# Key statistics of chunks 3 and 4 by VectorE from natural-layout tokens, instead of deviations on TensorE and squares on ScalarE

## The diff under test

For chunks 3 and 4 (the keys in slots 1024 to 2047) VectorE computes mean and variance with bn_stats and bn_aggr, as it does for the queries, from a second copy of these tokens, loaded in natural layout (512 KB, one DMA more, issued ahead of `three` and of the experts' weights). The tasks dev:3 and dev:4 leave TensorE's and ScalarE's lists. The statistics run where var:3 and var:4 stand in VectorE's list; all other orders stay. The second layer norm's statistics move to other slots of their buffers. `NCH` is 5, `CT` is 4, `NA` is 2.

```diff
--- before.py
+++ after.py
@@ -80,6 +80,8 @@
 LAST_CHUNKS = [q for q, m in enumerate(MAXES) if m[4]]
 MAX_END = [sum(m[0] <= f for m in MAXES) for f in range(len(PHASES))]
 
+NATURAL = 3
+SECOND = NA + (NCH - NATURAL) * CT
 NPROB = 16
 RING = 7
 WARM = 12
@@ -125,8 +127,8 @@
 
 IN_ACC = ("av", "sdown", "combine")
 PE_ORDER = """
-dev:1@6 center@0 K:0@6 K:1@0 dev:2@1 K:2@6 rows:0,0@2 rows:0,1@3 rows:0,2@1 dev:3@4 rows:0,3@3 K:3@5 rows:1,0@2 rows:1,1@0 rows:1,2@1 rows:1,3@3
-max:0@2 max:1@0 max:2@6 V:1@1 dev:4@2 rows:2,0@0 V:2@3 max:3@6 max:4@4 rows:2,1@0 max:5@1 rows:2,2@6 rows:2,3@2 max:6@0 max:7@4 max:8@1 max:9@6 V:3@5
+dev:1@6 center@0 K:0@6 K:1@0 dev:2@1 K:2@6 rows:0,0@2 rows:0,1@3 rows:0,2@1 rows:0,3@3 K:3@5 rows:1,0@2 rows:1,1@0 rows:1,2@1 rows:1,3@3
+max:0@2 max:1@0 max:2@6 V:1@1 rows:2,0@0 V:2@3 max:3@6 max:4@4 rows:2,1@0 max:5@1 rows:2,2@6 rows:2,3@2 max:6@0 max:7@4 max:8@1 max:9@6 V:3@5
...
@@ -149,7 +151,7 @@
...
 """
 ACT_ORDER = """
-dev:1 center hi:0 dev:2 hi:1 rows:0,0 dev:3 rows:0,3 rows:1,0 rows:1,1 rows:1,2 hi:2 rows:1,3 V:1 rows:2,0 dev:4 rows:2,1 rows:2,2 V:2 hi:3 rows:2,3
+dev:1 center hi:0 dev:2 hi:1 rows:0,0 rows:0,3 rows:1,0 rows:1,1 rows:1,2 hi:2 rows:1,3 V:1 rows:2,0 rows:2,1 rows:2,2 V:2 hi:3 rows:2,3
...
@@ -226,7 +228,7 @@
 USE, BEFORE = ring_uses()
 
 
-def layer(nc, xq_in, xT_in, one_in, two_in, three_in, ew_in, maxima, out):
+def layer(nc, xq_in, xT_in, one_in, two_in, three_in, xk_in, ew_in, maxima, out):
     with ExitStack() as ctx:
         def sb(name, shape, dt, to=ctx):
             return to.enter_context(nc.sbuf_tensor(name, shape, dt))
@@ -241,8 +243,8 @@
         masked = sb("masked", [P, 2, CW], F32)
         mhalf = sb("mhalf", [P, CT], F32)
         veps = sb("veps", [P, NT + 2 * NA], F32)
-        stats = sb("stats", [P, 2 * NA, 6], F32)
-        mv = sb("mv", [P, 2 * NA, 2], F32)
+        stats = sb("stats", [P, SECOND + NA, 6], F32)
+        mv = sb("mv", [P, SECOND + NA, 2], F32)
         rstd = sb("rstd", [P, NT + 2 * NA], F32)
         meansq = sb("meansq", [P, NT + NA], F32)
         centre = sb("centre", [P, P], F32)
@@ -292,6 +294,7 @@
         roped = sb("roped", [P, 2, CW], F32, prepared)
         preq = sb("preq", [P, NA, NH, ROWS], F32R, prepared)
         prek = sb("prek", [P, 2, CT, NH, ROWS], F32R, prepared)
+        xk = sb("xk", [P, (NCH - NATURAL) * CT, D], F32, prepared)
         prepared.close()
         ssg = sb("ssg", [P, NA, CW], F32)
         spot = sb("spot", [P, QUARTERS, CW], F32R)
@@ -335,7 +338,7 @@
         acc = ctx.enter_context(nc.psum_tensor("acc", [P, CW], F32))
         ring = ctx.enter_context(nc.psum_tensor("ring", [P, RING, CW], F32))
 
-        names = """w_in wo_in tab_in two_in three_in xq_in id_pool mem_pool zero_pool pad_pool
+        names = """w_in wo_in tab_in two_in three_in xq_in xk_in id_pool mem_pool zero_pool pad_pool
...
             qm_pool pm_dve nm_dve mh_dve mt_dve mt_out
             caus_pool av_pe ot_act rs_dve x2h_act x2l_dve x2l_pool
@@ -494,6 +497,7 @@
                 load_turned(n)
             sp.dma_start(two[:, T_MASK:], two_in[:, T_MASK:]).then_inc(s["two_in"], 16)
             sp.dma_start(one[:, O_WO:], one_in[:, O_WO:]).then_inc(s["wo_in"], 16)
+            sp.dma_start(xk[:], xk_in).then_inc(s["xk_in"], 16)
             sp.dma_start(three[:], three_in).then_inc(s["three_in"], 16)
             for f, n in enumerate(LOADS):
                 if f:
@@ -1057,6 +1061,11 @@
                 statistics(range(NA), [xq[:, t] for t in range(NA)], 0)
 
             def chunk_variance(n):
+                if n >= NATURAL:
+                    first = (n - NATURAL) * CT
+                    dve.wait_ge(s["xk_in"], 16)
+                    statistics(range(NA + first, NA + first + CT), [xk[:, first + t] for t in range(CT)], TILE0[n])
+                    return
                 taken(dve, "dev", n)
...
 
@@ -1149,7 +1158,7 @@
 
             def second_statistics(a):
                 taken(dve, "y", a)
-                statistics([NA + a], [yacc[:, a]], TAIL0 + a)
+                statistics([SECOND + a], [yacc[:, a]], TAIL0 + a)
 
             def second_normalised(a):
                 k = TAIL0 + a
@@ -1157,7 +1166,7 @@
                 if a == 0:
                     written(dve, "rows", NCH - 1, NG - 1)
                     written(dve, "V", NCH - 1)
-                dve.tensor_scalar(x2n[:, a], yacc[:, a], mv[:, NA + a, 0:1], rstd[:, k:k + 1], ALU.subtract, ALU.mult).then_inc(s["xn_dve"], 1)
+                dve.tensor_scalar(x2n[:, a], yacc[:, a], mv[:, SECOND + a, 0:1], rstd[:, k:k + 1], ALU.subtract, ALU.mult).then_inc(s["xn_dve"], 1)
 
             def x2_low(a):
                 dve.wait_ge(s["x2h_act"], a + 1)
@@ -1384,7 +1393,7 @@
 
 def build(nc):
 
-    shapes = dict(xq=(P, NA, D), xT=(P, OWN + S), one=(P, ONE_END), two=(P, TWO_END), three=(P, THREE_END), ew=(P, NX, 3, D))
+    shapes = dict(xq=(P, NA, D), xT=(P, OWN + S), one=(P, ONE_END), two=(P, TWO_END), three=(P, THREE_END), xk=(P, (NCH - NATURAL) * CT, D), ew=(P, NX, 3, D))
...
     args.append(nc.dram_tensor("maxima", (2, P, ROWS), F32, kind="Internal").ap())
     args.append(nc.dram_tensor("out", (P, NA, D), F32, kind="ExternalOutput").ap())
@@ -1437,7 +1446,7 @@
         two = np.concatenate([flat(a) for a in (kcos, ksin, heads, mask, iota, rw, rb)], axis=1)
         in_maps.append({"xq_in": by_tile(x[own]),
...
-                        "two_in": np.ascontiguousarray(two), "three_in": np.ascontiguousarray(three), "ew_in": ew})
+                        "two_in": np.ascontiguousarray(two), "three_in": np.ascontiguousarray(three), "xk_in": by_tile(x[tokens][(NATURAL - 1) * CW:]), "ew_in": ew})
     nc = bacc.Bacc("TRN2", target_bir_lowering=False, num_devices=NCORES)
     build(nc)
     res = run_bass_kernel_spmd(nc, in_maps, core_ids=list(range(NCORES)))
```

## The program it belongs to

```python
def _layernorm(x, axis=-1, eps=1e-05):
    m = jnp.mean(x, axis=axis, keepdims=True)
    v = jnp.var(x, axis=axis, keepdims=True)
    return (x - m) / jnp.sqrt(v + eps)

# in _L0_attn_ref
Q, K, V = (proj(W_Q), proj(W_K), proj(W_V))
cos, sin = _rope_tables(S, D_K)
Q = _apply_rope(Q, cos, sin)
K = _apply_rope(K, cos, sin)
scores = jnp.einsum('bhsd,bhtd->bhst', Q, K) / jnp.sqrt(jnp.float32(D_K))
scores = jnp.where(causal[None, None], scores, -jnp.inf)
attn = jax.nn.softmax(scores, axis=-1)
out = jnp.einsum('bhst,bhtd->bhsd', attn, V)

x = x + _L0_attn_ref(_layernorm(x, axis=-1), W_Q, W_K, W_V, W_O)
x = x + _L0_ffn_ref(_layernorm(x, axis=-1), ...)
```

## Baseline

| | |
|---|---|
| time, median of 3 | 134.04 us (133.63 to 134.2) |
| profiled execution, span of its slowest core (6) | 134.8 us |
| spans of the other cores | 129.7 to 130.8 us |
| busy on core 6: PE, DVE, ACT, POOL | 126.1, 99.9, 84.3, 56.0 us |
| mean granted clock: core 6, the others | 0.987, 1.000 |
| DMA: moved, mean rate | 9.87 MB, 73 GB/s |

### Its profile

How to read it: one execution, slowest core, us unless ns; L and a number is a source line. 1 busy time by engine, 2 the same in 40 slices (tenths; PEclk the granted TensorE clock), 3 DMA queues, 4 the chain that set the end, 5 groups by cost and what they waited for, 6 DMA issues and landing times.

```text
span 134.8 us, 4699 instructions; the slowest of 8 cores (129.7 to 134.8 us)
## 1 busy us (share of the span) xinstructions
PE 126.1 (94%) x1724; PEld 102.4 (76%) x1724; DVE 99.9 (74%) x314; ACT 84.3 (63%) x232; POOL 56.0 (42%) x127
## 2 busy tenths in 40 slices
PE   5979999859989999699999999999999999999993
PEld 5868999637667888578887787777888797678782
DVE  5248999957779999699999989787533788544550
ACT  3138999935593975495689485659850367719420
POOL 7345866715763466004514101439940100089100
PEclk9999999995999999999999999999999999999999
DMA  3999991000000000610940570000000000000000
GB/s 108 191 259 327 339 324 49 4 7 5 0 9 5 6 5 5 194 47 5 309 166 5 165 307 0 10 1 7 0 5 0 5 2 5 0 0 7 0 24 19
DMA packets 4614, 9.87 MB, mean 73 GB/s; under 512 B 1776, under 2 KB 2800, under 8 KB 4592
## 3 DMA queue, kind: packets, MB, share of 16 engines
q1 hardware_dynamic: 4592, 9.57, 22.7%
HBM read 9.31 MB, written 0.26 MB: 71 GB/s over the span
## 4 chain that ended last, share of the span: by engine, by line
PE 80%; DMA 9%; DVE 3%; ACT 3%; POOL 2%; issue 1%; POOLq 0%
PE ring L757 54%; PE acc L757 14%; DMA maxima<-mturned 6%; PE ring L812 4%; DMA qbd<-maxima 3%; PE ring L767 2%; PE ring L995 2%; PE ring L952 2%; ACT prob L662 1%; ACT square L635 1%; POOL qbd L566 1%; DVE masked L1105 1%; PE ring L864 1%; POOL preq L558 1%; ACT preq L647 0%
## 5 line engine op out<-in xcount | busy, mean ns | idle before, releaser
L662 ACT ACTIVATE prob<-ring 128x512 f32<-128x512 f32 (+3 forms) x96 | 40.2, 480 | 15.7 <-PE ring L757 13.5
L757 PE MATMUL ring<-qbd,kst 128*128 128x512 f32 (+2 forms) x96 | 30.9, 388 | 3.4 <-DMA qbd<-maxima 3.2
L1108 DVE TENSOR_REDUCE pmax<-ring 128x1 f32<-128x512 f32 x48 | 31.6, 679 | 2.1 <-PE ring L757 1.9
L757 PE MATMUL ring<-kst,qbd 128*128 128x512 f32 (+1 forms) x80 | 26.3, 397 | 0.4 <-POOL qbd L566 0.4
L578 POOL TENSOR_SCALAR_AFFINE_SELECT prob<-prob 128x64 f32<-128x64 f32 x64 | 16.0, 263 | 25.3 <-ACT prob L662 24.0
L757 PEld LDWEIGHTS ring<-qbd,kst 128*128 128x128 f32 x96 | 17.2, 193 | 8.4 <-DMA qbd<-maxima 3.8
L1105 DVE CUSTOM_DVE_ANT_0 masked<-ring,two 128x256 f32<-128x256 f32 (+1 forms) x32 | 17.4, 550 | 2.9 <-PE ring L757 2.8
L757 PEld LDWEIGHTS acc<-prob,vext 128*9 128x9 f32 x768 | 16.0, 92 | 3.9 <-issue 1.9
L757 PE MATMUL acc<-prob,vext 128*9 128x128 f32 (+7 forms) x768 | 18.5, 246 | 0.0
L757 PEld LDWEIGHTS ring<-kst,qbd 128*128 128x128 f32 x80 | 13.9, 190 | 3.0 <-POOL qbd L566 0.6
L532 POOL TENSOR_TENSOR rstd<-veps,mhalf 128x4 f32<-128x4 f32 (+2 forms) x7 | 6.3, 905 | 16.8 <-DVE veps L1053 13.7
(11 more groups left out here) (172 smaller groups left out, 221.1 us busy)
## 6 DMA issues: line engine op xcount, KB each, us to landing
ew<-ew_in SPq DMA_DIRECT2D x9, 768.0 KB, 5.8
xT<-xT_in SPq DMA_DIRECT2D x4, 256.0 KB, 5.8
two<-two_in SPq DMA_DIRECT2D x1, 304.0 KB, 7.4
one<-one_in SPq DMA_DIRECT2D x1, 208.5 KB, 3.4
three<-three_in SPq DMA_DIRECT2D x1, 162.0 KB, 7.5
two<-two_in SPq DMA_DIRECT2D x1, 130.0 KB, 4.8
xq<-xq_in SPq DMA_DIRECT2D x1, 128.0 KB, 3.3
xT<-xT_in SPq DMA_DIRECT2D x1, 128.0 KB, 4.4
```

The lines of the kernel that those rows point to most:

```text
L662: act.activation(prob[:, u % NPROB, :, col0(u):], scores[:, :, col0(u):], ACT.Exp, scale=SCALE).then_inc(read_sem("scores", u), 1)
L757: return nc.tensor.matmul(o, a, b, start=start, stop=stop, skip_group_check=True)
L1108: dve.tensor_reduce(found, bank("max", q)[:, 0:w], AX, ALU.max).then_inc(read_sem("max", q), 1)
```

## On the chip

Slower: a run takes 2.1% more time than it did.

The changed kernel took 136.09 us (median of 4, 135.37 to 136.95), the kernel before 134.12 us beside it. The ratio is 1.0209, interval 1.0129 to 1.0289: slower, though the interval does not settle whether by more than 2%. Over all 44 executions of the kernel before that ran beside the experiments, its medians were 134.46 and 134.5 us, and 136.09 us is 1.6 us above that.

A forecast was written before the change was run, and what follows sets the result against it. VectorE was taken to set the pace up to the transposed maxima, whose way through DRAM leads to the first scores. 134.0 + 3.0 (statistics) - 0.2 (earlier rows) = 136.8 us, between 135.4 and 138.6 us; slower 89%.

The forecast's parts named there:

- VectorE sets the pace and the new data cost no wait: From 14.31 to 22.6 us VectorE runs nearly gapless; the 512 KB land at about 14.5 us, before VectorE needs them at 15.6.
- The statistics cost 1.5 us a chunk, 3.0 us in all: Four statistics and four aggregations per chunk, ahead of the first transposed maxima in VectorE's queue, delay these by 2 x 1.5 us.
- Nothing behind the maxima gives the delay back: After the first scores, little slack was seen that would give back the 3.0 us delay.
- its strongest counter-argument: Maxima's store falls from 3.87 to 1.4-1.7 us, lighter TensorE and ScalarE give 0.5 us: 134.2 us; within half a per cent 8%.
- The delay goes through the maxima's way to DRAM and back: The chain ending last runs from transposed maxima through their DRAM store (3.87 us) and return into qbd to the first scores.
- Less work on TensorE and ScalarE gains 0.2 us: Matmuls (1.06 us) and squares (about 1.15 us) per chunk removed; VectorE does not wait for them, so 0.2 us for earlier rows.
- A longer idle stretch adds up to 1.5 us of lower clock, which the slowest core has paid already: TensorE's longer wait before the first scores could prolong the slowest core's lower clock (0.85 over 28.5-40 us), up to about 1.5 us.

## Review

### Why the prediction was right in direction and range, and where its steps missed

The forecast was 136.8 us (135.4 to 138.6), slower; the kernel took 136.09 us. Below, the median core is the median span of the eight cores, averaged over executions, and a core has fallen when the granted clock of its TensorE was below 0.995 in the mean.

The main cause of what was measured has two parts. First, VectorE sets the pace ahead of the first scores, and two sets of statistics make the median core 1.4 us longer: 130.8 us over 44 executions of the kernel before, 132.2 us changed, and back to 130.6 us with the statistics left out. Second, the statistics and the missing deviations together open a wait of 1.84 us on TensorE, and in each of the four executions the slowest core was one whose granted clock had fallen, 2.2 us above the median core. With the eight deviation matmuls of chunk 4 put back into that wait, their result read by nobody, the kernel took 134.60 us and no core fell; with all deviations and squares put back beside the statistics it took 134.16 us.

Four kernels that all load the second copy of the tokens separate the two. With the old work (deviations and squares of chunks 3 and 4) kept and no statistics the time was 133.07 us, with neither, so that the variance of these keys is not computed, 134.75 us, with both 134.16 us, and with statistics in place of the old work (the change) 136.09 us. So the statistics cost 1.1 us beside the old work and 1.3 us without it, and taking the old work away cost 1.7 us without statistics and 1.9 us with them, nearly all of it in the slowest core, as the median core moved by 0.2 to 0.3 us. Against the kernel before the change shows only 1.6 us of these 3.0 us, because that kernel mostly loses on one core too: about 135.0 us in the 23 of 44 executions whose slowest core had fallen, 133.3 us in the others. The changed kernel has only four executions (135.37 to 136.95 us), so its differences are good to a few tenths at best.

- **VectorE sets the pace and the new data cost no wait: right.** With only the 512 KB load added the kernel took 133.07 us. With the statistics left out the stretch from chunk 2's rotation to the transposed maxima was 8.0 us, as before; with them 10.3 us, whether the deviations were there or not.
- **The statistics cost 1.5 us a chunk, 3.0 us in all: mis-sized.** A set takes 1.17 to 1.19 us until its variance is ready (four statistics in 0.78 us, four aggregations in 0.39 us), and two delay the transposed maxima by 10.32 - 8.08 = 2.24 us. The aggregations were sized from a pair of them up to the operation behind, 0.33 us, and doubled; a second pair adds almost nothing to that.
- **Nothing behind the maxima gives the delay back: wrong.** Before, the maxima's store took 2.35 us on a core at full clock; issued 2.8 us later it took 1.44 us. Of the 2.24 us, 1.57 reach the first scores. The forecast had this effect as its strongest counter-argument, and it came about on the ordinary cores, at 0.9 instead of 2.2 to 2.5 us.
- **The delay goes through the maxima's way to DRAM and back: incomplete.** With chunk 4's statistics moved behind the transposed maxima these were 1.15 us earlier and the first scores 0.2 us; the time stayed, 136.26 us. VectorE also has to read the maxima whose PSUM banks TensorE needs next: there TensorE waited 0.73 us for the first such reading behind the statistics and then worked up to the scores, with no wait for the transposed maxima.
- **Less work on TensorE and ScalarE gains 0.2 us: wrong in sign.** Beside the same load and without statistics, taking deviations and squares away raised the time from 133.07 to 134.75 us. The 1.06 us of chunk 4's matmuls had stood exactly where TensorE waits for VectorE, and that place has no wait in the kernel before. Without them it has 0.71 us, with the statistics as well 1.84 us, and with statistics and matmuls 0.34 us.
- **A longer idle stretch adds up to 1.5 us of lower clock, which the slowest core has paid already: half right.** The kernel before has a fallen slowest core in 23 of 44 executions, in its one profiled execution behind a different wait (2.15 us for the maxima), and the changed kernel in 4 of 4. The forecast looked for the longer idle time ahead of the first scores, where the wait on core 0 in fact shrank from 0.66 to 0.22 us; the new one is 9 us earlier. There the granted clock is 0.60 and 0.55 in the two 2 us stretches behind it, about half of full, 1.2 instead of 2.4 GHz. The profiled executions of two more kernels with this wait, the one with chunk 4's statistics behind the maxima and the one with chunk 3's alone, fell at the same place (0.69 and 0.50, 0.67 and 0.50). What it costs by measurement is the difference to the kernel with eight filler matmuls, 136.09 - 134.60 = 1.5 us, or to the one with all old work back, 1.9 us. The Trainium skill, TensorE: Matmul & The Clock Gate, "What's actually happening", says that the lower clock is the default and activity releases it; by that rule idle time is what to look for ahead of a fallen stretch, and the trace agrees: full clock up to the wait, about half behind it, and full again in the stretch from 23 us, with TensorE busy in between.

So a sum too large by 1.4 us on the common path (3.0 - 0.2 = 2.8 forecast, 1.4 measured in the median core) was about half made up by what one core loses, which the forecast had booked as paid. The nearness of 136.8 to 136.09 is partly luck.

What stays open: why only one core of eight falls behind the same 1.84 us; where the fallen cores fell in the executions without a profile; why the kernel with nothing but a load more had a fallen core in 1 of 10 executions against 23 of 44 before (its wait for the maxima was 0.2 to 0.7 us, against 0.6 to 0.7 us and, on one core, 2.15 us); and why the kernel with neither old work nor statistics took 133.97 to 134.47 us even in the four executions in which no core fell. Filling the wait with other work than matmuls was not tried.

### What to carry to other kernels

Before taking work off an engine because it is "not the one waited for", look at what it does in front of its waits: there the work may cost nothing and keep TensorE's clock up. In a program on eight cores that is timed by the slowest, compare median core and slowest core separately, since a rare loss on one core of eight becomes the rule for the whole. And when a delay is said to go through one chain, move that link alone: here buffers read by the same engine held the end just as late.

### What the runs showed of the hardware

- TensorE at full clock waited 1.84 us and one core came back at about half of its clock for 3 to 4 us (matmuls 1.92 instead of 1.06 us for eight), while seven cores waited as long and kept 1.00; in ten executions with this wait split into two of 0.37 and 0.34 us no core fell.
- The fall need not follow the wait at once: behind a wait of 2.15 us for the maxima a core of the kernel before was granted 0.90 over the next 2.5 us and 0.50 over the 2 us after them.
- The first store of the 16 KB of maxima took 2.1 to 2.6 us (3.2 and 3.9 us on two cores) in the kernels without statistics, issued at 21.9 to 23.2 us, close behind or in the tail of the loads; in those with statistics, issued at 23.2 us or later, it took 1.4 to 1.6 us. That the loads are the reason is argued, not shown: on core 0 of the kernel before the store took 2.35 us though that core's queues moved only 14 GB/s in the first microsecond behind its issue. The Trainium skill, DMA: Bandwidth & Descriptors, "Latency and other measured facts", says that a lighter load on HBM makes the fixed cost of a transfer smaller; the later stores would agree, the 14 GB/s beside 2.35 us does not bear it out. The 3.87 us on one core of the kernel before is not explained by it.
- Four statistics of 128x128 take 0.86 us and four aggregations 0.36 us of VectorE, 1.2 us together, against 0.16 us for adding epsilon to sums that ScalarE had accumulated.
